# A decoder kernel: cross-attention scores of four units at a time in four banks, with one bank for the transposed weights

### What is the reference?

```python
q = (queries @ wq_w + wq_b).reshape(B, S, H, DK).transpose(0, 2, 1, 3)
k_proj = keys @ wk_w + wk_b
v_proj = values @ wv_w + wv_b
k_ext = jnp.concatenate([k_proj, jnp.broadcast_to(mk, (B, MEM, H * DK))], axis=1)
v_ext = jnp.concatenate([v_proj, jnp.broadcast_to(mv, (B, MEM, H * DV))], axis=1)
...
scores = jnp.einsum('bhsd,bhtd->bhst', q, k) / jnp.sqrt(jnp.float32(DK))
attn = jax.nn.softmax(scores, axis=-1)
out = jnp.einsum('bhst,bhtd->bhsd', attn, v)
out = out.transpose(0, 2, 1, 3).reshape(B, S, H * DV)
return out @ wo_w + wo_b
```

### Which lines change?

From unit 72 on (the self-attention and the first 8 units of cross-attention stay as they are) TensorE makes the scores of four units in step 4k, in banks 0 to 3. VectorE and ScalarE take the maxima and the exponentials of the first two in step 4k and of the other two in step 4k+1, ahead of what else they do in these steps. Before, VectorE took two maxima in every even step, and ScalarE one exponential in every step. Bank 3 now belongs to the scores, so that the transposed weights of all units of cross-attention go to bank 4, and the transposes of a unit wait for the copy of the unit before it; before, they waited for the copy of the second unit before.

```diff
-        ps_s, PT_BANK, LAST_PT_BANK = ps[0:3], 3, 4
+        PT_BANK, LAST_PT_BANK = 3, 4
...
-        score_bank = lambda u: u % 3
+        GROUPS = NS + 8
+        score_bank = lambda u: ps[u % 3 if u < GROUPS else u % 4]
...
-        pt_bank = lambda n: ps[PT_BANK if n < NS // 2 else PT_BANK + n % 2]
+        pt_bank = lambda n: ps[PT_BANK if n < NS // 2 else LAST_PT_BANK]
+
+        def scored_at(v):
+
+            if 0 <= v < GROUPS:
+                return (v, v + 1) if v % 2 == 0 else ()
+            return (v + v % 4, v + v % 4 + 1) if GROUPS <= v < UNITS and v % 4 < 2 else ()
...
-                    if 0 <= v < UNITS:
-                        exponentials(v)
+                    for u in (v,) if 0 <= v < GROUPS else scored_at(v):
+                        exponentials(u)
...
-                    if v % 2 == 0 and 0 <= v < UNITS:
-                        for u in (v, v + 1):
-                            dve.wait_ge(scores_raw, u + 1)
-                            nc.vector.tensor_reduce(nmax[:, u % RING:u % RING + 1], ps_s[score_bank(u)][:, 0:keys_of(u)], AX.X, ALU.max, negate=True).then_inc(maxed, 1)
+                    for u in scored_at(v):
+                        dve.wait_ge(scores_raw, u + 1)
+                        nc.vector.tensor_reduce(nmax[:, u % RING:u % RING + 1], score_bank(u)[:, 0:keys_of(u)], AX.X, ALU.max, negate=True).then_inc(maxed, 1)
...
-                    if u >= 2:
+                    if u >= GROUPS + 4:
+                        pe.wait_ge(exped, u - 2)
+                    elif u >= GROUPS:
+                        pe.wait_ge(exped, GROUPS)
+                        pe.wait_ge(pt_copied[(NS // 2 - 1) % 2], NS // 4)
+                    elif u >= 2:
                         pe.wait_ge(exped, u - 1)
...
-                    if 1 <= n <= NS // 2:
+                    if n == NS // 2:
+                        pe.wait_ge(o_split, LAST_IN_PT_BANK + 1)
+                    elif n >= 1:
                         pe.wait_ge(pt_copied[(n - 1) % 2], (n - 1) // 2 + 1)
-                    elif n == NS // 2 + 1:
-                        pe.wait_ge(o_split, LAST_IN_PT_BANK + 1)
-                    elif n >= 2:
-                        pe.wait_ge(pt_copied[n % 2], n // 2)
...
-                    if v % 2 == 0 and 0 <= v < UNITS:
+                    if 0 <= v < GROUPS and v % 2 == 0:
                         scores(v)
+                    if GROUPS <= v < UNITS and v % 4 == 0:
+                        scores(v)
+                        scores(v + 2)
```

More of the change, by code:

```diff
@@ L392, in exponentials @@
                         act.wait_ge(pt_raw, pt_of(u - RING) + 1)
-                    nc.scalar.activation(pexp[:, r, 0:n], ps_s[score_bank(u)][:, 0:n], ACT.Exp, bias=nmax[:, r:r + 1],
+                    nc.scalar.activation(pexp[:, r, 0:n], score_bank(u)[:, 0:n], ACT.Exp, bias=nmax[:, r:r + 1],
                                          accum_out=sums[:, r:r + 1]).then_inc(exped, 1)
@@ L590, in scores @@
                             of = slice(64 * h, 64 * h + 64)
-                            last = nc.tensor.matmul(ps_s[score_bank(u + h)][:, 0:n], q[a][of, tok(s)], k[b][of, :], start=(a == 0 and b == 0), stop=(b == 1))
+                            last = nc.tensor.matmul(score_bank(u + h)[:, 0:n], q[a][of, tok(s)], k[b][of, :], start=(a == 0 and b == 0), stop=(b == 1))
                             if b == 1:
```

### Where does the old version spend its time?

One profiled execution on the slowest core, in us unless ns is written; L12 is line 12 of the kernel. 1 busy time (PEld: TensorE's weight loads), 2 busy tenths in 40 slices (PEclk: granted clock), 3 DMA queues, 4 the chain that ended last, 5 costly groups with the idle time before them and its releaser, 6 DMA issues. The chain is left out here.

```text
span 1658.8 us, 29002 instructions
## 1 busy us (share of the span) xinstructions
PE 1429.4 (86%) x9778; PEld 1175.4 (71%) x9778; DVE 1198.4 (72%) x2518; ACT 1017.4 (61%) x2460; POOL 929.2 (56%) x914
## 2 busy tenths in 40 slices
PE   3687999999999999599999999168899976999991
PEld 3565777777777777489999999135555546999991
DVE  2566776676676676576999999478898971868874
ACT  2666665655565565234787877357777853558883
POOL 3687454444444444206999998037677761068771
PEclk9799999999999999779999999579999995999995
DMA  4010000000000000245566663254343312127674
GB/s 139 17 49 7 27 8 8 2 8 8 2 8 8 1 2 1 97 193 208 198 225 221 220 224 137 113 179 142 124 144 121 135 58 77 52 93 260 243 219 165
DMA packets 53828, 171.60 MB, mean 103 GB/s; under 512 B 13546, under 2 KB 22708, under 8 KB 45236
## 3 DMA queue, kind: packets, MB, share of 16 engines
q1 hardware_dynamic: 44852, 145.63, 24.6%
q0 software_dynamic: 8832, 24.13, 4.6%
HBM read 151.12 MB, written 18.61 MB: 102 GB/s over the span
## 5 line engine op out<-in xcount | busy, mean ns | idle before, releaser
L300 POOL TENSOR_TENSOR a_pexp<-a_pexp,a_rsum 128x384 f32<-128x384 f32 (+1 forms) x320 | 245.7, 786 | 283.0 <-DVE a_rsum L501 283.0
L393 ACT ACTIVATE a_pexp<-a_ps,a_nmax 128x384 f32<-128x384 f32 (+1 forms) x320 | 181.3, 568 | 175.2 <-DVE a_nmax L497 175.1
L1518 PE MATMUL m_ps<-m_xT,m_w1s 128*128 128x256 f32 x1848 | 277.8, 287 | 2.4 <-DVE m_xT L1328 1.1
L1536 PE MATMUL m_ps<-m_w2s,m_hs 128*128 128x256 f32 x1848 | 271.3, 283 | 3.1 <-DVE m_hs L1356 1.6
L1518 PEld LDWEIGHTS m_ps<-m_xT,m_w1s 128*128 128x128 f32 x1848 | 243.8, 191 | 5.6 <-issue 1.6
L1536 PEld LDWEIGHTS m_ps<-m_w2s,m_hs 128*128 128x128 f32 x1848 | 239.9, 189 | 5.3 <-issue 3.0
L497 DVE TENSOR_REDUCE a_nmax<-a_ps 128x1 f32<-128x384 f32 (+1 forms) x320 | 153.9, 522 | 68.8 <-PE a_ps L591 67.8
L1758 POOL TENSOR_TENSOR s_hc<-s_h,s_bc_rows 128x1024 f32<-128x1024 f32 x64 | 150.8, 2359 | 81.9 <-DVE s_h L2000 81.7
L984 POOL DMA_INDIRECT m_xrow<-table,m_row_from x92 | 98.6, 1072 | 153.9 <-DVE m_row_from L1270 127.6
L2000 DVE TENSOR_TENSOR_SCAN s_h<-s_dps,s_inp 128x512 f32<-128x512 f32 x128 | 148.9, 1204 | 0.0
L607 PE MATMUL a_ps<-a_ident,a_pexp 128*128 128x128 f32 x896 | 145.2, 275 | 3.4 <-ACT a_pT L255 3.0
(11 more groups left out here) (332 smaller groups left out, 3387.6 us busy)
## 6 DMA issues: line engine op xcount, KB each, us to landing
s_bc_rows<-s_bc_table SPq DMA_DIRECT2D x64, 512.0 KB, 3.7
m_w<-in_down SPq DMA_DIRECT2D x29, 1024.0 KB, 6.0
m_w<-in_up SPq DMA_DIRECT2D x23, 1024.0 KB
m_w<-in_up SPq DMA_DIRECT2D x24, 512.0 KB
m_w<-in_down SPq DMA_DIRECT2D x24, 512.0 KB
m_w<-results SPq DMA_DIRECT2D x4, 1024.0 KB, 7.9
m_fin<-results SPq DMA_DIRECT2D x4, 1024.0 KB, 7.9
tokens<-in_x SPq DMA_DIRECT2D x8, 256.0 KB, 6.8
```

The source lines that it names most:

```text
L300: nc.gpsimd.tensor_tensor(pexp[:, r, 0:n], pexp[:, r, 0:n], rsum[:, r:r + 1].to_broadcast([128, n]), ALU.mult).then_inc(normed, 1)
L393: nc.scalar.activation(pexp[:, r, 0:n], ps_s[score_bank(u)][:, 0:n], ACT.Exp, bias=nmax[:, r:r + 1], accum_out=sums[:, r:r + 1]).then_inc( ...
L1518: last = nc.tensor.matmul(ps_hid[ft % RING], w1s[wb][wp][:, k, ft * 128:(ft + 1) * 128], xT[:, j % 2, xp, k, :], start=(k == 0 and wp == 0 ...
L1536: last = nc.tensor.matmul(ps_y[j % 2][:, s, :], hs[hp][:, ft % RING, s * 128:(s + 1) * 128], w2s[wb][wp][:, ft, :], start=(ft == 0 and s = ...
```

### What were the times without the change?

| What | Value |
|---|---|
| median of 3 runs | 1660.31 us |
| profiled execution, its own time | 1660.81 us |
| profiled execution, span | 1658.8 us |
| TensorE (PE) busy, whole span | 1429.4 us (86%) |
| VectorE (DVE) / ScalarE (ACT) / GpSimd (POOL) busy | 1198.4 / 1017.4 / 929.2 us |
| from 400 to 450 us: PE / DVE / ACT / POOL busy | 49.44 / 32.79 / 29.96 / 22.89 us of 50 |
| granted TensorE clock from 400 to 450 us | 1.00 |
| mean time of one score maximum, DVE L497, 250 to 690 us | 550 ns |
| mean time of one exponential, ACT L393, and its read-out | 589 ns and 202 ns |
| mean time of one high part of k, ACT L383 / low part, DVE L459 | 481 / 483 ns |
| mean time of one copy of transposed weights, DVE / ACT L257 | 548 / 479 ns |

### What did the forecast say?

Cross-attention was taken as bound by TensorE: waits of 70 + 21 + 12 = 103 us against 26 us gained made 77 us slower, with a little taken off: 1727 us, range 1685 to 1765.

### Faster or slower?

The kernel now needs 7.1% more time.

The changed kernel took 1780.16 us (median of 10 runs, 1775.21 to 1785.25) beside 1661.27 us of the kernel before (median of 10, 1655.98 to 1666.01): a ratio of 1.0715, 95% interval 1.0695 to 1.0735, so 119 us slower. The direction was forecast; the time lies above the range.

What follows compares the result with a forecast made beforehand.

Steps and rivals of the forecast that it cites:

- The waits: Cross-attention transposes wait for the one bank's copy of the unit before: 70 + 21 + 12 = 103 us over all groups.
- heavy groups: Groups whose steps 4k and 4k+1 both drain a projection: about 3.2 us of wait in each of some 22.
- The chain itself: Maxima, exponentials, parts, copy on VectorE and ScalarE: ends 7.2 us after scores begin; TensorE wants the bank at 4 to 5.
- The groups with fewer projections: 14 more cross-attention groups, forecast to wait 1.5 us each for the bank, 21 us in all.
- The light ones: 26 other groups: a wait of 0.45 us each, 12 us in all, which the gain just pays.
- The early order: More work ahead of the copies: two exponentials (0.67 us each) in step 4k, two more and two maxima (1.02 us) in 4k+1.
- The gain of fewer switches: TensorE goes in and out of scores half as often: 0.42 us in each of 62 groups, some 26 us saved.
- The sum: Cross-attention waits of 103 us against 26 us gained: 77 us slower.
- The 10 us taken off that sum: A little taken off the 77 us, because the summed chain has each engine late at every step.
- The rival forecast for the other side: VectorE and ScalarE catch up between heavy groups, copies end within jobs, saved switches remain: 1640 us; faster given 7%.

### Why the prediction had the direction right and the time too low

A group is the stretch from one making of four units' scores to the next. Eight of them are a batch of 32 steps, and a group has the number of its first step there (0, 4, ... 28); 4k is the first step of any group.

**The main cause.** The kernel got 119 us slower because the transposed weights of cross-attention lost their second bank. TensorE, which hardly waited in this stage before, waited 88.5 us there for the copy of the unit just before. With two score banks lent to the transposes of two steps in four, and all else as in the change, the time fell from 1780 to 1679 us. One bank in the kernel before, with nothing else of the change, took it to 1715 us. Scores of four on top of that made 1732 us, the early maxima and exponentials, with the clock held up, 1742 us, and the lower clock 1780 us.

**The waits: right in mechanism, a little too large.** I forecast that the copies would end late behind the early maxima and exponentials wherever projections of k and q are drained, with a wait of 3.2 us in heavy groups of four units. At full clock such groups (0, 16 and 20) grew by 2.4 to 2.5 us net (9.83 us against 7.46), where the forecast was 2.8 us net of the gain. In one such group of the changed kernel, which began at 485.03 us, the late copy ended 6.9 us after the scores began, near the forecast of 7.2 us. But TensorE wanted the bank only 5.0 us after them (4.8 us in group 20 of that batch, at full clock), where the sum had taken 4, and so it waited 2.01 us. The chain itself was summed a little high: I took 0.67 us for each exponential with its read-out, and in the trace they follow each other 0.57 us apart. The groups with fewer projections, priced at 1.1 us net, grew by 1.8 us (28) and 0.8 us (24). The light ones, forecast 0, changed by +0.1 us (4), −0.3 us (8) and +0.7 us (12). In the last batch two groups grew from 5.2 to 7.3 us even at full clock, and the one ahead of them from 6.8 to 12.0 us (at 0.86), and I had priced them as light ones. There the jobs are gone that lie between two transposes in the other batches; that this is the cause is likely, but no run shows it.

**The early order.** It was part of the forecast and is borne out as a multiplier of the one bank: with the old order of maxima and exponentials the changed kernel took 1732 us, 48 us less. Most of this is the clock, which stayed at 1.00 up to the last batch of that kernel. With the early order and the waits filled, so that the clock stayed up too, the kernel took 1742 us, so the order by itself is worth some 10 us.

**The gain of fewer switches: too large.** The sum took two idle gaps, 0.17 and 0.25 us, in full for each of 62 groups, 26 us. In a light group where nothing waits, with two score banks lent to the transposes, the scores of four saved 0.25 us (7.21 against 7.46 us), so about 16 us over 62 groups. A weight load idles after scores of four as after scores of two:

```profile
504.11 0.19 PEld L602 LDWEIGHTS a_ps<-a_ks_high,a_qs_high 64*128 64x128 f32 x2 [0.38 <-issue]
...
505.37 0.76 PEld L572 LDWEIGHTS a_ps<-a_region 128*128 128x128 f32 x6 [0.26 <-issue]
```

The scores of four units take 1.26 us from their first load to the next other load, those of two took 0.72 us, so a second pair behind the first costs 0.54 us: 0.18 us less than before, not 0.25 us. The gap ahead of a group's first scores is no saving: it is 0.38 us here and was 0.39 us before. With the 0.17 us ahead of the second pair, which is gone, this would make 0.35 us for a group; why the group shows 0.25 us stays open. TensorEngine Tiling (Array Packing) in the Trainium skill, section Key Properties, says that a change of the tiling mode drains TensorE; the gaps at both sides of the scores in this trace agree (0.38 and 0.26 us here).

**The step that failed: TensorE's clock.** The sum had no term for it and took all durations at the granted clock of 1.00 that cross-attention had before. With the waits the granted clock fell: in six of seven batches groups 28 and 0 ran at 0.83 to 0.87 (a mean of stretches at 2.4 and at 1.2 GHz), in one batch groups 16 and 20 as well, and the last batch from group 20 on at 0.67. In the three groups ahead of the first of these falls, at 321 us, the engine was busy for 8.31 of 11.48, 7.58 of 9.84 and 7.54 of 8.21 us; before the change it was busy without a gap in most groups (7.45 of 7.45 us). When the waits were filled with transposes of no use, the clock stayed at 1.00 in these groups, they went from 10.8 and 11.4 us to 9.2 and 9.8 us, and the kernel took 1742 us. So the lower clock cost 38 us by the medians, and 32 us as seen inside cross-attention, which is more than a quarter of the loss. TensorE: Matmul & The Clock Gate in the Trainium skill, Part 1, What's actually happening, says that the gate follows how busy TensorE has lately been; the run with the filled waits agrees. What decides between two groups that are equally busy, one at 1.00 and one at 0.85, this trace does not show.

**The sum.** At full clock the change costs 1742 − 1660 = 82 us; the forecast's terms gave 103 − 26 = 77 us, with the waits and the gain both too large. That the two are so close is in part luck. The 22 heavy groups were forecast at 62 us net and grew by about 51 us (2.4 us in each of 21), while the last three groups, forecast at nothing, grew by 9 us with the waits filled. The 10 us taken off that sum, on the ground that it had each engine late at every step, went the wrong way, and with 38 us for the clock the time is above the upper end of 1765 us.

**The rival forecast for the other side**, that VectorE and ScalarE would catch up since neither is full, fell: in a group 0 VectorE was busy for 4.8 of 11.4 us and its copy was still late, because of what stands ahead of it in its fixed order and not because of its load.

### What carries over to other kernels?

A second buffer between a full engine and engines that work in a fixed order is worth more than the busy shares say: what counts is the time from the fill to the emptying, with all that stands ahead of the emptying in program order. When a change puts waits of about 2 us into an engine that ran without a gap, add a term for its clock: here the lower clock turned a loss of some 82 us into one of 119 us. And a gap at a switch is not saved in full when half of the switches go; measure a stretch that waits for nothing.

### What did the runs show of the hardware that was not expected?

Work of no use made the kernel faster: some 12 transposes of the identity in a wait (1.47 us of TensorE in one place) kept the granted clock at 1.00 in groups that had run at 0.85, and took 38 us off 1780 us (32 us of it inside cross-attention). The clock did not fall with every wait: group 20 of the changed kernel ran at 1.00 with TensorE busy for 7.57 of 9.83 us, and groups 28 and 0, of the same kind, ran at 1.00 in the first batch and at 0.85 in later ones. So a group with the same work, at the same place of its batch, took 9.85 us in one batch and 11.40 us in another. And in the run with two score banks lent to the transposes a late group of the last batch ran at 1.00 with TensorE busy for only 4.57 of 6.07 us.
